# A fused graph-network kernel: VectorE takes the input's layer norm and low halves between the bucket counts and the rest of the slot computation

## The chip, the cores and the metric

The kernel runs on one core of one Trainium2 chip, in one launch. The metric is the device time in microseconds (us) of that launch. TensorE (PE) does the matrix products and transposes, VectorE (DVE), ScalarE (ACT) and GpSimd (POOL) the elementwise work, and SyncE (SP) issues most of the DMAs. Each engine runs its own program in order and waits on semaphores.

## The reference

The input `x` has 1024 nodes of 768 numbers. There are 17408 edges. Four blocks follow each other, each with a residual and a layer norm ahead of it: a graph attention network (two layers), a mixture of experts, a relational graph network (three layers), and a second mixture of experts. The front of the kernel belongs to the first of them:

```python
def gat_layer(x, W, a_s, a_d, b, edge_index, concat):
    h = (x @ W).reshape(n, H, C)                     # 8 heads of 768
    alpha_s = jnp.einsum('nhc,hc->nh', h, a_s)
    alpha_d = jnp.einsum('nhc,hc->nh', h, a_d)
    e = jax.nn.leaky_relu(alpha_s[src] + alpha_d[dst], NEG_SLOPE)
    m = jax.ops.segment_max(e, dst, num_segments=n)
    e = jnp.exp(e - m[dst])
    denom = jax.ops.segment_sum(e, dst, num_segments=n)
    msg = h[src] * (e / (denom[dst] + EPS))[:, :, None]
    return jax.ops.segment_sum(msg, dst, num_segments=n) + b
x = x + _L0_gnn_ref(_layernorm(x, axis=-1), ...)     # two gat layers, 8 heads, then 1
x = x + _L0_ffn_ref(_layernorm(x, axis=-1)[None], ...)[0]
x = x + _L1_gnn_ref(_layernorm(x, axis=-1), ...)
x = x + _L1_ffn_ref(_layernorm(x, axis=-1)[None], ...)[0]
```

## The kernel before, in words

The engine programs are written out by hand, each instruction stands where the code puts it, and semaphores tie the engines together. The change touches the first 70 us of the programs of VectorE and ScalarE. Two lines of work begin there and meet later.

**The products of layer 1.** The input `XL` (128 partitions, 8 tiles of 768) is normalized on VectorE: `BN_STATS` and `BN_AGGR` per tile, a variance row `rstd`, a square root on ScalarE, a reciprocal, and 8 scalings of `XL`. TensorE waits for all 8 (`s_ln`), then transposes in 12 groups (`s_xt_mm`). ScalarE copies each group to its high half `XTh`, and VectorE subtracts that from the group in PSUM and gets the low half `XTl`. Every product of this kernel is three matmuls of high and low halves, so the weights are split too: ScalarE rounds `W1r` to `W1h` (`high_half`), and the difference `W1l` is taken on GpSimd for head 0 and on VectorE for later heads. Then TensorE computes 8 heads, i from 0 to 7, each in 16 groups j from 0 to 15 (two column halves of 8 node tiles) of 18 matmuls. ScalarE takes each group out of PSUM into `HS`. VectorE takes the attention dots `dots(i, t)` of a node tile once its second half is there, from j = 9 on, the last one (t = 7) in the next head; and `W1l` of the next head at j = 9, and at j = 1 of the head itself.

**The adjacency counts.** VectorE makes a key per edge, a one-hot over 24 buckets, a running count by scan (`running`), and the bucket counts `bk`. Two small products on TensorE sum them over the partitions (`s_tot`). The rest of the slot computation turns these into a slot per edge, `row` (`s_row`). GpSimd then writes the edge codes with 136 indirect DMAs, one per column of `row`, into `slots` in DRAM. When the last has landed (`s_scat`), SyncE loads `slots` as records into `recs` (`s_recs`). From head i = FREE = 4 on, TensorE counts the edges with one-hot products between the groups of the layer (`pairs(g)`), from operands that VectorE makes out of `recs` (`hots(g)`). `pairs(0)` stands ahead of group j = 0 of head 4 in TensorE's program, so nothing of head 4 starts before it; `hots(0)` stands on VectorE behind the wait for `recs`, and that behind `dots(3, 6)`.

GpSimd's order is: constants, `W1l` of head 0 (two halves), the wait for `row`, 136 indirect DMAs.

Of the kernel before, what the change touches and what calls it, by code (L numbers as in the profile page):

```python
# [4 lines left out]
fp32 = mybir.dt.float32  # L5
# [9 lines left out]
MULT, ADD, SUB, MAX, MIN = ALU.mult, ALU.add, ALU.subtract, ALU.max, ALU.min  # L15


class Chain:
# [5 lines left out]
    def step(self, ins):  # L24
        self.k += 1
        return ins.then_inc(self.sem, 1)

    def sync(self):
        self.eng.wait_ge(self.sem, self.base + self.k)
# [12 lines left out]
def build(nc, io, out):  # L42
# [3 lines left out]
    NT = N // P  # L46
    KD = D // P
# [7 lines left out]
    NH = N // 2  # L55
# [10 lines left out]
          ('L1_gnn_w_rel2', 'L1_gnn_w_root2', 'L1_gnn_b2'),  # L66
          ('L1_gnn_w_rel3', 'L1_gnn_w_root3', 'L1_gnn_b3')]
    RIN = [io[w].shape[0] for _, w, _ in RG]
    ROUT = [io[w].shape[1] for _, w, _ in RG]
    assert EC * P == E and EC % 2 == 0 and CAP0 == 320  # L70

    ctx = ExitStack()
    with ctx:
        def sb(name, shape, dt=fp32):
            return ctx.enter_context(nc.sbuf_tensor(name, shape, dt))

        def sem(name):
            return ctx.enter_context(nc.semaphore(name))
# [21 lines left out]
        def part(name, at, shape, dt=fp32r):  # L100

            n = 1
            for d in shape:
                n *= d
            assert at + n <= WORDS
            return nc.alloc_sbuf_tensor_at(name, [P] + shape, dt, offset=base + 4 * at)
# [5 lines left out]
        def cut(name, at, shape, dt=fp32):  # L112

            n = 1
            for d in shape:
                n *= d
            assert 4 * at + n * {fp32: 4, i32: 4, u32: 4, bf16: 2, fp16: 2, u16: 2}[dt] <= 4 * WORDS
            t_ = nc.alloc_sbuf_tensor_at(name, [P] + shape, dt, offset=base + 4 * at)
            return t_[(slice(None),) * (1 + len(shape))]


        XTh = part("XTh", 0, [KD, N])
        XTl = part("XTl", 6144, [KD, N])
        XL = cut("XL", 12288, [NT, D])
# [139 lines left out]
        mv = sb("mv", [P, NT, 2])  # L264
        rstd = sb("rstd", [P, NT])
# [19 lines left out]
        s_x = sem("s_x")  # L285
        s_zero = sem("s_zero")
        s_var = sem("s_var")
        s_std = sem("s_std")
        s_ln = sem("s_ln")
        s_xt_mm = sem("s_xt_mm")  # L290
        s_xt_ev = sem("s_xt_ev")
# [4 lines left out]
        s_xt_hi = sem("s_xt_hi")  # L296
# [147 lines left out]
        def bank(b, n=512):  # L444
            return psum[:, b, 0:n]
# [726 lines left out]
        def _(act):  # L1172
            ch = Chain(act, ach)

            def high_half(i, hf):

                act.wait_ge((s_w1a, s_w1b)[hf], i * 16 + 16)
                if i:
                    act.wait_ge(s_h_mm, i * 16 + (hf - 1) * 8)
                act.activation(W1h[:, hf], W1r[:, hf], ACT.Copy).then_inc(s_w1h, 1)  # L1180
            high_half(0, 0)
            high_half(0, 1)
            act.wait_ge(s_var, 1)
            act.activation(rstd[:, :], rstd[:, :], ACT.Sqrt).then_inc(s_std, 1)
            act.wait_ge(s_tot, 3)
            act.activation(b1c[:, :], psum[:, 2, 0:(H1 + 2) * KD], ACT.Copy).then_inc(s_b1_ev, 1)
            for g in range(2 * KD):
                k, hf = g // 2, g % 2
                act.wait_ge(s_xt_mm, g + 1)
                act.activation(XTh[:, k, hf * NH:(hf + 1) * NH], bank(4 + g % 4), ACT.Copy).then_inc(s_xt_hi, 1)  # L1190

            for i in range(H1):
                for j in range(16):
                    hf, t = j // NT, j % NT
# [111 lines left out]
            for g in range(16):  # L1306
                t, c = g // 2, g % 2
                act.wait_ge(s_ac_mm, g + 1)
                act.activation(ACC[:, t, c * HD:(c + 1) * HD], bank(BACK[g % 3], HD), ACT.Copy).then_inc(s_ac_ev, 1)
            for n in range(2 * NT):  # L1310
                hf, s = n // NT, n % NT
# [129 lines left out]
            for g in range(2 * KD):  # L1441
                k, hf = g // 2, g % 2
# [27 lines left out]
        def _(dve):  # L1470
            ch = Chain(dve, dch)
            step, sync = ch.step, ch.sync

            def norm_stats(xv, t):
                for h in range(2):
                    step(dve.bn_stats(stats[:, t, h, :], xv[:, t, h * HD:(h + 1) * HD]))
                sync()
                step(dve.bn_aggr(mv[:, t, :], stats[:, t, :, :]))

            def normalize(xv, o_):  # L1480

                for t in range(NT):
                    norm_stats(xv, t)
                sync()
                dve.tensor_scalar(rstd[:, :], mv[:, :, 1], EPS, None, ADD).then_inc(s_var, 1)
# [22 lines left out]
            step(dve.tensor_copy(bk[:, 0, 1:NBK + 1], running[:, :, EC - 1]))  # L1508
            sync()
            dve.tensor_tensor(bk[:, 2, 0:NBK], bk[:, 0, 1:NBK + 1], bk[:, 0, 0:NBK], SUB).then_inc(s_cnt, 1)  # L1510
            dve.wait_ge(s_tot, 2)

            step(dve.tensor_scalar(bki, bank(1, NBK), float(2 * P - 1), None, ADD))
# [27 lines left out]

            step(dve.tensor_copy(iotah, iota))
            step(dve.tensor_copy(identb[:, :], ident[:, :]))

            dve.wait_ge(s_x, 16)
            normalize(XL, XL)
            dve.wait_ge(s_std, 1)
            step(dve.reciprocal(rstd[:, :], rstd[:, :]))
            sync()
            for t in range(NT):  # L1550
                dve.tensor_scalar(XL[:, t, :], XL[:, t, :], mv[:, t, 0:1], rstd[:, t:t + 1], SUB, MULT).then_inc(s_ln, 1)
            for g in range(2 * KD):
                k, hf = g // 2, g % 2
                d = slice(hf * NH, (hf + 1) * NH)
                dve.wait_ge(s_xt_hi, g + 1)
                dve.tensor_tensor(XTl[:, k, d], bank(4 + g % 4), XTh[:, k, d].bitcast(fp32), SUB).then_inc(s_xt_ev, 1)  # L1556

            step(dve.tensor_tensor(cmp[0:1], iota[0:1, 0:NG].unsqueeze(2).to_broadcast([1, NG, NBK]),
                                   bk[0:1, 4, 0:NBK].unsqueeze(1).to_broadcast([1, NG, NBK]), ALU.is_ge))
# [78 lines left out]
            for a in range(2):  # L1638
                d = slice(a * NT * NH, (a + 1) * NT * NH)
# [163 lines left out]
            for n in range(2 * NT):  # L1803
                hf, s = n // NT, n % NT
# [7 lines left out]
                if s == NT - 1:  # L1812

                    d = slice(hf * NH, (hf + 1) * NH)
# [6 lines left out]
            for g in range(16):  # L1821
                t, hf = g // 2, 1 - g % 2
# [92 lines left out]
            for j in range(6):  # L1915
                m, hf = j // 2, j % 2
# [3 lines left out]
            for n in range(2 * NT):  # L1920

                t, k = n // 2, n % 2
# [10 lines left out]
                t, hf = n // 2, n % 2  # L1933
# [52 lines left out]
            for lay in range(3):  # L1986
# [21 lines left out]
                for half in range(2):  # L2008
# [7 lines left out]
                    for g in range(8 * half, 8 * half + 8):  # L2016
                        t, hf = g // 2, g % 2
# [4 lines left out]
                with dve.Fori(0, R) as r:  # L2022
# [6 lines left out]
                    for half in range(2):  # L2029
# [15 lines left out]
                        for g in range(8 * half, 8 * half + 8):  # L2045
                            t, hf = g // 2, g % 2
# [8 lines left out]
            for g in range(16):  # L2055
                t, hf = g // 2, g % 2
# [62 lines left out]
```

## Time and profile before

| | |
|---|---|
| median of 3 runs | 3764.59 us (3764.3 to 3768.28) |
| profiled execution, its own time | 3770.14 us |
| its span | 3768.4 us |
| PE busy, share of the span | 3318.4 us, 88% |
| DVE busy | 1650.1 us, 44% |
| ACT busy | 1142.5 us, 30% |
| POOL busy | 1099.1 us, 29% |

The span is what the trace covers, and the execution's own time is 1.7 us longer. The profiled execution is 5.5 us above the median of the runs, so differences are worked out inside the trace and then put on the median. A busy PE is not PE at its peak, since matmuls are pipelined. The granted clock in the tables is TensorE's, as a share of 2.4 GHz.

### The profile page before, as it was taken

The page shows a single profiled execution, that of the slowest core. Times are in us where ns is not written, and L with a number is a line of the kernel's source. Part 1 is how long each engine was busy: PE and PEld are TensorE (multiplying, and loading weights), DVE is VectorE, ACT ScalarE, POOL GpSimd, SP SyncE. Part 2 cuts the span into 40 slices and gives each one's busy share as a digit, 9 for nine tenths or more (in the row PEclk, how much of TensorE's full clock was granted, in tenths as well). Part 3 has the DMA queues.
Part 4 walks back from the last instruction along what each step waited for, and adds up shares of the span by engine and source line. Part 5 has one row for each costly group of instructions (what it writes and reads, how often), then busy time and mean ns, then how long its engine had stood idle before and what let it go on. Part 6 is the DMA issues. An engine that isn't in the chain of part 4 may idle for free.

```text
span 3768.4 us, 39442 instructions
## 1 busy us (share of the span) xinstructions
PE 3318.4 (88%) x15269; PEld 2725.6 (72%) x15297; DVE 1650.1 (44%) x2465; ACT 1142.5 (30%) x1611; POOL 1099.1 (29%) x624
## 2 busy tenths in 40 slices
PE   3999993999999999988969982999989999999765
PEld 3998872777788888845435552888879998899664
DVE  7457888888866666452320005111122111221301
ACT  1224444555556565431001112211122211211111
POOL 5740003766676776400010003213211110111000
PEclk9999996999999999988988996999989999999867
DMA  2442233233334443302034324101111110210136
GB/s 96 135 120 83 85 103 139 95 110 97 103 100 144 144 145 109 106 7 76 1 123 155 134 81 160 45 29 51 33 45 52 52 32 20 72 50 32 63 136 225
DMA packets 194150, 337.96 MB, mean 90 GB/s; under 512 B 22004, under 2 KB 129840, under 8 KB 193112
## 3 DMA queue, kind: packets, MB, share of 16 engines
q1 hardware_dynamic: 131544, 282.56, 22.4%
q10 hardware_dynamic: 54272, 36.18, 3.1%
q0 software_dynamic: 8192, 17.32, 1.4%
q8 instruction: 90, 1.47, 0.2%
q14 instruction: 52, 0.43, 0.0%
HBM read 266.08 MB, written 71.57 MB: 90 GB/s over the span
## 4 chain that ended last, share of the span: by engine, by line
PE 68%; DVE 15%; issue 6%; ACT 4%; POOL 4%; DMA 3%; SPq 0%; ACTq 0%; DVEq 0%; POOLq 0%
PE psum L839 31%; PE psum L814 17%; PE psum L1054 4%; DVE junk L1655 3%; PE psum L918 2%; PE psum L919 2%; PE psum L920 2%; PE psum L1006 2%; DVE PMf L1682 2%; POOL RWl L771 1%; PE psum L859 1%; PE psum L992 1%; ACT HBh L1239 1%; DVE PMf L1688 1%; PE psum L1027 1%
## 5 line engine op out<-in xcount | busy, mean ns | idle before, releaser
L771 POOL TENSOR_TENSOR RWl<-RWr,RWh 128x768 fp32r<-128x768 f32 (+1 forms) x80 | 153.8, 1925 | 803.8 <-ACT RWh L1394 803.7
L839 PE MATMUL psum<-RWh,YTl 128*128 128x384 f32 (+1 forms) x1120 | 386.6, 345 | 0.0
L839 PE MATMUL psum<-RWl,YTh 128*128 128x384 f32 (+1 forms) x1120 | 386.6, 345 | 0.0
L839 PE MATMUL psum<-RWh,YTh 128*128 128x384 f32 (+1 forms) x1120 | 386.6, 345 | 0.0
L814 PE MATMUL psum<-AF,HHt 128*128 128x512 f32 x960 | 374.4, 390 | 0.0
L814 PE MATMUL psum<-AF,HLt 128*128 128x512 f32 x960 | 373.9, 389 | 0.0
L692 POOL TENSOR_TENSOR HBl<-HBr,HBh 128x1024 fp32r<-128x1024 f32 x96 | 243.0, 2532 | 274.3 <-ACT HBh L1239 274.3
L839 PE MATMUL psum<-PMh,HBh 128*128 128x512 f32 x768 | 305.6, 398 | 0.3 <-DVE PMl L1694 0.3
L839 PE MATMUL psum<-PMh,HBl 128*128 128x512 f32 x768 | 299.5, 390 | 0.0
L839 PE MATMUL psum<-PMl,HBh 128*128 128x512 f32 x768 | 299.5, 390 | 0.0
L1401 ACT ACTIVATE YTh<-psum 128x512 fp32r<-128x512 f32 x160 | 93.8, 597 | 659.0 <-PE psum L814 562.8
L2050 DVE SCALAR_TENSOR_TENSOR RAt<-psum,inv_r,RAt 128x384 f32<-128x384 f32 (+1 forms) x144 | 92.2, 640 | 427.6 <-PE psum L839 381.2
L839 PE MATMUL psum<-W1h,XTh 128*128 128x384 f32 x768 | 269.5, 351 | 1.7 <-DVE XTl L1556 1.7
L839 PE MATMUL psum<-W1h,XTl 128*128 128x384 f32 x768 | 257.3, 335 | 0.0
L839 PE MATMUL psum<-W1l,XTh 128*128 128x384 f32 x768 | 256.9, 335 | 0.0
L918 PE MATMUL psum<-OTh,W2h 128*128 128x512 f32 x576 | 229.5, 399 | 29.2 <-DVE OTl L1719 28.2
L696 POOL TENSOR_TENSOR W2l<-W2r,W2h 128x768 fp32r<-128x768 f32 x96 | 239.5, 2495 | 23.4 <-ACT W2h L1245 21.9
L919 PE MATMUL psum<-OTl,W2h 128*128 128x512 f32 x576 | 226.7, 394 | 0.0
L920 PE MATMUL psum<-OTh,W2l 128*128 128x512 f32 x576 | 226.3, 393 | 0.0
L1998 DVE TENSOR_TENSOR YTl<-psum,YTh 128x512 fp32r<-128x512 f32 x134 | 90.6, 690 | 300.4 <-ACT YTh L1401 300.4
L839 PEld LDWEIGHTS psum<-RWh,YTl 128*128 128x128 f32 x1120 | 210.3, 188 | 6.2
L839 PEld LDWEIGHTS psum<-RWl,YTh 128*128 128x128 f32 x1120 | 210.3, 188 | 6.2
(291 smaller groups left out, 6544.2 us busy)
## 6 DMA issues: line engine op xcount, KB each, us to landing
HBr<-hs_d SPq DMA_DIRECT2D x96, 512.0 KB, 3.4
W2r<-in_L_gnn_W_dram SPq DMA_DIRECT2D x96, 384.0 KB, 3.1
EW<-in_L_ffn_w_dram SPq DMA_DIRECT2D x24, 1152.0 KB, 9.1
hs_d<-HS ACTq DMA_DIRECT2D x64, 384.0 KB, 2.7
W1r<-in_L_gnn_W_dram SPq DMA_DIRECT2D x16, 1152.0 KB, 7.5
AR<-adj_d SPq DMA_DIRECT2D x18, 1024.0 KB, 5.9
GW<-in_L_ffn_w_dram SPq DMA_DIRECT2D x16, 1152.0 KB, 7.9
RWr<-in_L_gnn_w_rel_dram SPq DMA_DIRECT2D x39, 384.0 KB, 3.1
```

The costliest lines, as they stand in the source:

```text
L692: pool.tensor_tensor(HBl[:, n % 4], HBr[:, n % 2], HBh[:, n % 4].bitcast(fp32), SUB).then_inc(s_hl, 1)
L696: pool.tensor_tensor(W2l[:, m % 3, :], W2r[:, m % 2, :], W2h[:, m % 3, :].bitcast(fp32), SUB).then_inc(s_w2l, 1)
L771: pool.tensor_tensor(RWl[:, k, 0:fo], RWr[:, k % 2, 0:fo], RWh[:, k, 0:fo].bitcast(fp32), SUB).then_inc(s_rwl, 1)
L814: mm = pe.matmul(o_, l, r, start=(j == 0), stop=(j == len(pairs) - 1))
L839: mm = pe.matmul(o_, l, r, start=(j == 0), stop=(j == n - 1))
L918: pe.matmul(bank(o_), wh, oh, start=first, stop=False)
L919: pe.matmul(bank(o_), wh, ol, start=False, stop=False)
L920: mm = pe.matmul(bank(o_), wl, oh, start=False, stop=last)
L1054: mm = pe.matmul(bank(2 + 2 * (m % 2) + n, CAP0), w[:, k, m * P:(m + 1) * P], DT[:, k, :], start=(k == 0), stop=(k == KD - 1))
L1401: act.activation(YTh[:, n, :], bank(n % 4), ACT.Relu if root and lay else ACT.Copy).then_inc(s_yh, 1)
L1655: step(dve.tensor_tensor_reduce(junk_, mk[:, t, :], row_, 1.0, 3 * NEG, ADD, MAX, mx[:, 0, t:t + 1]))
L2050: dve.scalar_tensor_tensor(o_, bank(4 + g % 4, fh), inv_r[:, t:t + 1], o_, MULT, ADD).then_inc(s_z_ev, 1)
```

## The change

On VectorE the block from the wait for `x` (s_x) to the last `XTl` now stands right behind the bucket counts (`s_cnt`), and the rest of the slot computation, with `row`, `iotah` and `identb`, behind it. On ScalarE the first rounding of weights, `high_half(0, 0)`, moves behind the square root and the copy `b1c`, and the second, `high_half(0, 1)`, behind the 12 copies `XTh`. No instruction is added or taken away; the programs of TensorE, GpSimd and SyncE are the same. In the diff the block that moves is cut where its lines only repeat.

```diff
@@ ScalarE @@
-            high_half(0, 0)
-            high_half(0, 1)
             act.wait_ge(s_var, 1)
             act.activation(rstd[:, :], rstd[:, :], ACT.Sqrt).then_inc(s_std, 1)
             act.wait_ge(s_tot, 3)
             act.activation(b1c[:, :], psum[:, 2, 0:(H1 + 2) * KD], ACT.Copy).then_inc(s_b1_ev, 1)
+            high_half(0, 0)
             for g in range(2 * KD):
                 k, hf = g // 2, g % 2
                 act.wait_ge(s_xt_mm, g + 1)
                 act.activation(XTh[:, k, hf * NH:(hf + 1) * NH], bank(4 + g % 4), ACT.Copy).then_inc(s_xt_hi, 1)
+            high_half(0, 1)
@@ VectorE @@
             dve.tensor_tensor(bk[:, 2, 0:NBK], bk[:, 0, 1:NBK + 1], bk[:, 0, 0:NBK], SUB).then_inc(s_cnt, 1)
-            dve.wait_ge(s_tot, 2)
...
-            step(dve.tensor_scalar(bk[:, 8, 0:NBK], bk[:, 7, 0:NBK], -1.0, None, ADD))
-            sync()
-            step(dve.tensor_tensor(running, running, bk[:, 8, 0:NBK].unsqueeze(2).to_broadcast([P, NBK, EC]), ADD))
...
-            dve.scalar_tensor_tensor(row, sloti[:, 2, :], float(NCH), sloti[:, 1, :], MULT, ADD).then_inc(s_row, 1)
-
-            step(dve.tensor_copy(iotah, iota))
-            step(dve.tensor_copy(identb[:, :], ident[:, :]))
-
             dve.wait_ge(s_x, 16)
             normalize(XL, XL)
             dve.wait_ge(s_std, 1)
...
                 dve.tensor_tensor(XTl[:, k, d], bank(4 + g % 4), XTh[:, k, d].bitcast(fp32), SUB).then_inc(s_xt_ev, 1)
+
+            dve.wait_ge(s_tot, 2)
...
+            dve.scalar_tensor_tensor(row, sloti[:, 2, :], float(NCH), sloti[:, 1, :], MULT, ADD).then_inc(s_row, 1)
+
+            step(dve.tensor_copy(iotah, iota))
+            step(dve.tensor_copy(identb[:, :], ident[:, :]))
```

VectorE's program before, from the bucket counts `bk` on; the rows of the layer norm (`stats`, `mv`) go on behind it:

```order
L1510 TENSOR_TENSOR bk<-bk 128x24
L1513 TENSOR_SCALAR bki<-psum 128x24
...
L1524 SCALAR_TENSOR_TENSOR bk<-bk 128x24
L1526 TENSOR_SCALAR bk<-bk 128x24
L1528 TENSOR_TENSOR running<-running,bk 128x3264
L1530 TENSOR_TENSOR running<-running,onehot 128x3264
L1532 TENSOR_REDUCE slotf<-running 128x136
...
L1540 SCALAR_TENSOR_TENSOR row<-sloti 128x136
L1542 CAST iotah<-iota 128x1024
L1543 CAST identb<-ident 128x128
L1476 BN_STATS stats<-XL 128x6 x2
```

VectorE's program after the change, from the same instruction on (line numbers are those of the changed kernel):

```order
L1510 TENSOR_TENSOR bk<-bk 128x24
L1476 BN_STATS stats<-XL 128x6 x2
...
L1485 TENSOR_SCALAR rstd<-mv 128x8
L1514 RECIPROCAL rstd<-rstd 128x8
L1517 TENSOR_SCALAR XL<-XL,mv,rstd 128x768 x8
L1522 TENSOR_TENSOR XTl<-psum,XTh 128x512 x12
L1526 TENSOR_SCALAR bki<-psum 128x24
...
L1541 TENSOR_TENSOR running<-running,bk 128x3264
L1543 TENSOR_TENSOR running<-running,onehot 128x3264
L1545 TENSOR_REDUCE slotf<-running 128x136
...
L1553 SCALAR_TENSOR_TENSOR row<-sloti 128x136
```

The norm and the low halves have moved ahead of everything that leads to `row`; what follows `identb` (the row `cmp` and on) stands in the same place as before.

ScalarE's program at its start, as a difference:

```order
-L1180 ACT_TABLE_LOAD
-L1180 ACTIVATE W1h<-W1r 128x2304 x2
-L1184 ACT_TABLE_LOAD
-L1184 ACTIVATE rstd<-rstd 128x8
-L1186 ACTIVATE b1c<-psum 128x60
-L1190 ACTIVATE XTh<-psum 128x512 x12
+L1182 ACT_TABLE_LOAD
+L1182 ACTIVATE rstd<-rstd 128x8
+L1184 ACTIVATE b1c<-psum 128x60
+L1180 ACTIVATE W1h<-W1r 128x2304
+L1189 ACTIVATE XTh<-psum 128x512 x12
+L1180 ACTIVATE W1h<-W1r 128x2304
```

The two roundings `W1h`, which GpSimd's two subtractions `W1l` wait for, now stand behind `b1c` and behind the last `XTh`; one of the two table loads has gone.

## Rows read from the trace of the kernel before

**Rows 1.** Waits of the first 500 us: waiting group, releaser, us, times, longest

```profile
PE psum L830 <- DVE XL L1551: 36.4, 1, 36.4
...
PE psum L859 <- DVE D L1604: 3.2, 7, 1.7
```

**Rows 2.** Timeline to 28 us: start, duration, engine, line, operation [idle before]

```profile
16.32 2.12 ACT L1180 ACTIVATE W1h<-W1r 128x2304 fp32r<-128x2304 f32 x1 [14.22 <-DMA W1r<-in_L_gnn_W_dram]
...
17.36 0.18 DVE L1513 TENSOR_SCALAR bki<-psum 128x24 int32<-128x24 f32 x1 [1.21 <-PE psum L814]
...
18.52 10.04 POOL L682 TENSOR_TENSOR W1l<-W1r,W1h 128x2304 fp32r<-128x2304 f32 x2 [15.59 <-ACT W1h L1180]
18.54 5.08 DVE L1524 SCALAR_TENSOR_TENSOR bk<-bk 128x24 f32<-128x24 f32 x1
...
23.65 4.95 DVE L1526 TENSOR_SCALAR bk<-bk 128x24 f32<-128x24 f32 x1
```

**Rows 3.** DMA issues of the first 60 us: KB, us to landing

```profile
XL<-in_x_dram SPq DMA_DIRECT2D x1, 3072.0 KB, 10.7
```

**Rows 4.** Timeline from 42 to 87 us

```profile
42.50 0.30 DVE L1540 SCALAR_TENSOR_TENSOR row<-sloti 128x136 int32<-128x136 int32 x1
...
43.10 1.36 POOL L686 DMA_INDIRECT slots<-code,row  x1 [14.54 <-DVE row L1540]
...
43.45 1.01 DVE L1476 BATCH_NORM_STATS2 stats<-XL 128x6 f32<-128x384 f32 x2
...
52.95 0.20 ACT L1186 ACTIVATE b1c<-psum 128x60 f32<-128x60 f32 x1
...
53.31 5.00 DVE L1551 TENSOR_SCALAR XL<-XL,mv,rstd 128x768 f32<-128x768 f32 x8
53.68 1.16 POOL L686 DMA_INDIRECT slots<-code,row  x1 [0.30 <-issue]
...
62.94 4.46 ACT L1190 ACTIVATE XTh<-psum 128x512 fp32r<-128x512 f32 x8 [0.26 <-PE psum L830]
...
68.36 2.44 DVE L1558 TENSOR_TENSOR cmp<-iota,bk 1x2208 f32<-1x2208 f32 x1
68.50 0.45 PE L839 MATMUL psum<-W1h,XTh 128*128 128x384 f32 x1 [1.74 <-DVE XTl L1556]
...
81.25 5.18 DVE L1567 MEMSET A_r<- 128x6144 uint32 x1 [1.23 <-issue]
```

**Rows 5.** The 136 indirect DMAs: ns min/median/max, first and last start

```profile
L686 POOL DMA_INDIRECT slots<-code,row x136: 963/967/2729, 43.1 to 242.1; - x136
```

**Rows 6.** Busy us of those DMAs by stretch (count), granted clock, DMA share

```profile
98.00:126.00 28.00, 22.82 (x18) 1.00 0.53 135
126.00:148.00 22.00, 16.82 (x18) 1.00 0.37 117
```

**Rows 7.** Timeline of POOL, two of the indirect DMAs

```profile
122.65 2.73 POOL L686 DMA_INDIRECT slots<-code,row  x1 [0.31 <-issue]
...
210.12 1.44 POOL L686 DMA_INDIRECT slots<-code,row  x1 [5.70 <-issue]
```

**Rows 8.** Load of the records, the first work on it, and the chain's first `pairs` product

```profile
244.20 0.34 SPq L480 DMA_DIRECT2D recs<-slots  x1
...
DMA to landing us min/median/max: 1.8/1.8/1.8
...
267.80 0.25 DVE L1616 TENSOR_SCALAR recs<-recs 128x184 int32<-128x184 int32 x1
...
270.13 0.81 PE psum L859 x3
```

**Rows 9.** TensorE after a long idle time, and by stretch: busy us, granted clock

```profile
627.95 2.04 PE L814 MATMUL psum<-PS,ones 128*128 128x512 f32 x2 [54.27 <-POOL PS L714]
...
632.00:634.00 2.00, 2.00 (x8) 0.72 0.00 0
...
58.00:59.00 1.00, 0.63 (x3) 1.00 0.01 0
```

More of the change, by code:

```diff
@@ L1510, in _ @@
             dve.tensor_tensor(bk[:, 2, 0:NBK], bk[:, 0, 1:NBK + 1], bk[:, 0, 0:NBK], SUB).then_inc(s_cnt, 1)
+            dve.wait_ge(s_x, 16)
+            normalize(XL, XL)
+            dve.wait_ge(s_std, 1)
+            step(dve.reciprocal(rstd[:, :], rstd[:, :]))
+            sync()
+            for t in range(NT):
+                dve.tensor_scalar(XL[:, t, :], XL[:, t, :], mv[:, t, 0:1], rstd[:, t:t + 1], SUB, MULT).then_inc(s_ln, 1)
+            for g in range(2 * KD):
+                k, hf = g // 2, g % 2
+                d = slice(hf * NH, (hf + 1) * NH)
+                dve.wait_ge(s_xt_hi, g + 1)
+                dve.tensor_tensor(XTl[:, k, d], bank(4 + g % 4), XTh[:, k, d].bitcast(fp32), SUB).then_inc(s_xt_ev, 1)
             dve.wait_ge(s_tot, 2)
@@ L1543, in _ @@
             step(dve.tensor_copy(identb[:, :], ident[:, :]))
[L1545 to L1548, printed above, removed]
-            sync()
[L1550 to L1556, printed above, removed]
             step(dve.tensor_tensor(cmp[0:1], iota[0:1, 0:NG].unsqueeze(2).to_broadcast([1, NG, NBK]),
```

## The prediction

> **What bounds the kernel now.** I read the chain of work that ended last, then the timeline of its first 300 us, then the waits, then GpSimd's row of indirect DMAs. TensorE carries the time: its largest wait of the first 500 us is 36.4 us for the scaled `XL`, and it waits only 3.2 us for the one-hot operands of the edge counts [rows 1]. Its first product of layer 1 starts at 68.50 [rows 4]; from there it runs four heads, waits its longest 1.7 us for those operands [rows 1] and starts `pairs(0)` at 270.13 [rows 8], so the four heads end at 268.4. The reader is to see that a second line runs beside it. `row` is finished at 42.50 + 0.30 = 42.80 [rows 4], the 136 indirect DMAs start from 43.1 to 242.1 [rows 5], the records are issued at 244.20 and land 1.8 us later, at 246.0, and VectorE takes them up at 267.80, when the fourth head lets it [rows 8]. So the records lie ready for 267.80 - 246.0 = 21.8 us. That is all the room there is: the products may come up to 21.8 us earlier, if the records don't come later. The change moves both.
>
> **TensorE's side.** VectorE finishes the counts at 17.36 - 1.21 = 16.15 [rows 2]. `XL` lands 10.7 us after its issue, and that stands in SyncE's queue ahead of the load of `W1r` that ScalarE had by 16.32 [rows 2, 3], so the norm can start at once. From its first statistics to the first scaling it takes 53.31 - 43.45 = 9.86 us, the square root on ScalarE included [rows 4]: scaling starts at 26.0 and would end, 5.00 us later, at 31.0.
>
> Here a lock comes in. Before the change GpSimd's two subtractions `W1l` ran from 18.52 for 10.04 us, and in just that time two VectorE instructions on 24 elements a partition took 5.08 and 4.95 us, where another takes 0.18 [rows 2]. A VectorE instruction that meets such a subtraction stands still until it is over. Now ScalarE rounds `W1h` behind `b1c`; that one starts 52.95 - 43.45 = 9.5 us after the first statistics and takes 0.20 [rows 4], so rounding, 2.12 us [rows 2], runs from 25.85 to 28.0. GpSimd subtracts from 28.0, or 28.5 once the scaling then running is over, for 5.02 us. The remaining four or five scalings wait. I take the whole 5.0 us: of the two instructions that stood still one is the same kind as the scalings (`tensor_scalar`, SBUF to SBUF, float32). Bounds: 0 and 5.0. `XL` is ready at 36.0. From there to the first product is 68.50 - (53.31 + 5.00) = 10.2 us [rows 4], so it starts at 46.2, 22.3 us earlier. `W1l(0,0)` is there at 33.5, ahead of it. TensorE then comes to head 4 at 268.4 - 22.3 = 246.1.
>
> **The records' side.** The last `XTl` ends and the slot computation starts at 46.1 (before, `cmp` started at 68.36, 0.14 ahead of the products). ScalarE's last `XTh` ends at 62.94 + 4.46 = 67.40 before, 1.1 us ahead of the products [rows 4], so now at 45.1; `high_half(0, 1)` ends at 47.2, and GpSimd's second subtraction runs from about 47.3 to 52.4. VectorE is then among the small instructions: the two that stood still start 18.54 - 17.36 = 1.2 us behind `bki` [rows 2], now 47.3. So it stands again until 52.4. The rest, with both passes over `running`, took from 23.65 + 4.95 = 28.60 to 42.80, 14.2 us: `row` is ready at 66.6, which is 23.8 us later. Before, the same two subtractions cost this chain 10 us too, so the change saves it nothing: it moves behind 9.86 + 5.0 + 10.2 us of norm and transposes, and one lock of 5 us lies in that part now.
>
> The train of indirect DMAs starts 23.8 us later. Its length was 199.0 us for 135 steps [rows 5]. It is stretched where VectorE takes dots and `W1l`: 18 of them are busy 22.82 us in such a stretch and 16.82 in a quiet one, so a round costs 6.0 us [rows 6]. Before, three rounds (heads 0 to 2) fell into the train; the fourth began after 247 (a round comes every 50 us). Now the fourth round, from about 224 to 246, falls in as well, without its last subtraction, which stands behind `pairs(0)` and costs 2.73 - 0.97 = 1.8 [rows 5, 7]: +4.2. The scalings no longer lie beside the train, -0.2: the one DMA that met their start took 1.16 instead of 0.97 us [rows 4, 5]. So the last DMA starts at 242.1 + 23.8 + 4.0 = 269.9.
>
> By that row the 5.0 us of scalings cost the train 0.2. The Trainium skill, in "SBUF — State Buffer", section "A bandwidth-pool intuition that's wrong (but worth ruling out)", has GpSimd unable to write DMA descriptors while a VectorE instruction in a two-port mode runs, until that one ends. By that rule the train would have lost most of 5 us to the scalings before and would get it back now, and the forecast would be some 4.8 us lower; the trace does not agree with it here.
>
> From the last DMA's start to the records' landing is 246.0 - 242.1 = 3.9 us, and from VectorE's first work on them to `pairs(0)` 270.13 - 267.80 = 2.3 [rows 8]: 269.9 + 3.9 + 2.3 = 276.1. Before it was 270.13. **The meeting point comes 6.0 us later**, and TensorE, there since 246.1, waits 30 us. Bounds of this term by the locks: 5.0 less for each that doesn't bite.
>
> **The clock.** Behind a wait of 54.27 us TensorE restarted at 627.95 at half its clock, 1.2 GHz, and was back at 2.4 GHz at about 633.1 (0.72 over 632 to 634) [rows 9]. That is 5.1 us at half speed, 2.6 lost. Behind the 36.4 us at the kernel's start the rows grant full clock, 1.00 [rows 9]. A new wait of 30 us has these two as ends, 0 and 2.6. I take 2.0, since the 36 us stretch is the first of the execution and the new one, like the other, follows long work.
>
> **What costs nothing.** `high_half(0, 1)` and its subtraction end at 52.4 and are wanted at group 8, 46.2 + 25 = 71. The dots of head 0 are ready from about 75, while VectorE does `cmp` and the two memsets until about 86, at much the same time as before (the second memset ends at 81.25 + 5.18 [rows 4]); its `W1l` of head 1 is then done at about 90.5 and wanted at 96.1. That cover is 5.6 us; past it TensorE waits, but only inside its 30 us. SyncE's queue holds the loads for head 5 behind the records; they come no later against head 4 than before.
>
> **Sum.** +6.0 + 2.0 = +8.0 us. The trace's span would go from 3768.4 to 3776.4, the median from 3764.6 to **3772.6 us**. Within 0.2%, 7.5 us, is about what a measurement of this kernel can't tell from no change, so the forecast lies just over the edge: 0.21% slower.
>
> **The rivals.**
> - *One lock bites, not two.* The scalings go on beside GpSimd, or the second subtraction falls beside the reduction, and VectorE doesn't stand. For it: only instructions with a small count were seen standing. Against it: one of them is a `tensor_scalar` [rows 2]. +3.0, 3767.6 us.
> - *The other side: no lock bites.* `row` comes at 56.6, the meeting at 266.1, 4.0 us earlier than before, and the clock takes 2: -2.0, 3762.6 us. It turns on the delay of `row`: below 15.8 us (23.8 - 8.0) the change gains. Rows 2 speak against it.
> - *The train is shorter in its new place.* The 5.7 us pause ahead of one DMA at 210.12 [rows 7] was an accident of DMA traffic and doesn't come back: +8.0 - 5, 3767.6 us. The same price has a train that the scalings had slowed by their whole 5.0 us, against which the one DMA at 53.68 speaks [rows 4]; the two share this rival, the second with 0.02. (That is the rule of "SBUF — State Buffer" in the Trainium skill, above.)
> - *The train is stretched more*, since in head 0 the dots of six tiles now come in one run behind the memsets, and small instructions and DMAs meet oftener: +4, 3776.6 us.
> - *The room is enough after all*, and the products keep their 22.3 us: this asks for records 30 us earlier than I find, 3742 us.
>
> **How the numbers follow.** Forecast 0.58, one lock 0.14, no lock 0.05, shorter train 0.09, longer train 0.11, gain kept 0.03. The forecast's own range is 3769.5 to 3775.5, from the clock's bounds and 1 us each way on the train. Slower by over 0.2% takes two thirds of the forecast, 0.38, and the longer train: 0.49. Faster by over 0.2% is the kept gain and a little of the no-lock case: 0.04. The rest is 0.47. The range leaves out the kept gain, the no-lock case and half of the longest trains: 3766 to 3778.
>
> **What the changed profile would show.** First product at 46.2 (41 if the scalings aren't locked); a scaling of about 5.5 us; a small `bk` instruction of about 5 us near 47; `row` at 66.6; first indirect DMA at 66.9, the last at 270; TensorE's wait for the one-hot operand 30 us instead of 1.7; half clock from about 276 on. The forecast is wrong if the train ends before 265 or after 275, or if TensorE's wait there is below 15 us.

## The result

The changed kernel is slower. Its median over 5 runs is 3786.93 us (3779.05 to 3788.94), that of the kernel before over 5 runs 3766.21 us; the ratio is 1.0045, interval 1.0025 to 1.0064. A second comparison on another occasion, 8 runs against 24, gave 3782.08 against 3769.52 us: 1.0033, interval 1.0022 to 1.0044, some 12.4 us. The two intervals overlap, and the second is the narrower. I had forecast +8.0 us and a range up to 3778. The direction was right and so was the place of the loss; the size was too small, and the first median lies outside the range. The shift of the larger comparison, 12.4 us on the 3764.6 that I started from, would be 3777.0, just inside it.

In the profiled executions the span went from 3768.4 to 3780.2 us, so 11.8 us.

The chain of events of the front, in the timeline of the changed kernel (start, duration, engine, line, operation [idle before <- releaser]). They answer to [rows 2, 4]:

```profile
16.14 1.01 DVE L1476 BATCH_NORM_STATS2 stats<-XL 128x6 f32<-128x384 f32 x2
...
26.00 9.52 DVE L1517 TENSOR_SCALAR XL<-XL,mv,rstd 128x768 f32<-128x768 f32 x8
27.93 5.41 POOL L682 TENSOR_TENSOR W1l<-W1r,W1h 128x2304 fp32r<-128x2304 f32 x1 [25.00 <-ACT W1h L1180]
...
45.50 0.44 PE L839 MATMUL psum<-W1h,XTh 128*128 128x384 f32 x1 [1.74 <-DVE XTl L1522]
...
46.49 5.14 POOL L682 TENSOR_TENSOR W1l<-W1r,W1h 128x2304 fp32r<-128x2304 f32 x1 [13.15 <-ACT W1h L1180]
46.53 5.13 DVE L1537 SCALAR_TENSOR_TENSOR bk<-bk 128x24 f32<-128x24 f32 x1
...
66.17 0.30 DVE L1553 SCALAR_TENSOR_TENSOR row<-sloti 128x136 int32<-128x136 int32 x1
...
66.77 1.36 POOL L686 DMA_INDIRECT slots<-code,row  x1 [15.14 <-DVE row L1553]
```

Both locks are there: the 8 scalings took 9.52 us instead of 5.00, beside the first subtraction, and one small `bk` instruction stood for 5.13 us beside the second. The first product came at 45.50 (forecast 46.2, before 68.50), `row` at 66.47 (forecast 66.6, before 42.80).

The train of indirect DMAs, which answers to [rows 5], and the meeting of the two lines, which answers to [rows 8]:

```profile
L686 POOL DMA_INDIRECT slots<-code,row x136: 963/967/7212, 66.8 to 274.3; - x136
...
246.15 1.12 POOL L686 DMA_INDIRECT slots<-code,row  x1 [3.02 <-issue]
```

```profile
276.41 0.34 SPq L480 DMA_DIRECT2D recs<-slots  x1
278.29 0.26 DVE L1616 TENSOR_SCALAR recs<-recs 128x184 int32<-128x184 int32 x1 [31.86 <-DMA recs<-slots]
...
280.39 1.89 PE L859 MATMUL psum<-D,S 128*128 128x512 bf16 x4 [33.37 <-DVE D L1604]
```

The train is 207.5 us long instead of 199.0, VectorE now waits 31.86 us for the records (it used to find them ready), and TensorE stands 33.37 us for the one-hot operand. It had gained 23.0 us at its first product and meets the records 10.3 us later than before. It came to head 4 at 280.39 - 33.37 = 247.0, 21.5 us sooner than before: 1.5 us of the 23.0 went at the front, where the granted clock was 0.50 from about 46.4 to 49.8, and the wait covers them. Then its clock behind the wait. These are stretches of the changed kernel (us, PE busy, granted clock), to be set against [rows 9]:

```profile
280.00:282.00 2.00, 1.60 (x5) 0.50 0.00 0
282.00:284.00 2.00, 2.00 (x7) 0.50 0.00 0
284.00:286.00 2.00, 2.00 (x9) 0.67 0.03 8
286.00:288.00 2.00, 2.00 (x12) 1.00 0.37 123
```

After the long wait TensorE ran at 1.2 GHz until about 285.3, 4.9 us, half of which is lost: 2.5 us. The first transposes behind layer 1 show the sum, before (the first line) and after:

```profile
561.75 3.41 PE L880 MATMUL psum<-identb,MN 128*128 128x128 bf16 x32 [6.91 <-DVE MN L1644]
```

```profile
574.55 3.57 PE L880 MATMUL psum<-identb,MN 128*128 128x128 bf16 x32 [6.92 <-DVE MN L1644]
```

That is 12.8 us, 10.3 + 2.5. From here on the two kernels are the same program. Two executions of the changed kernel, 574.55 and 574.68 us here, end at 3780.2 and 3786.8: what set these two apart by 6.6 us lies behind the part that the change touches. The start of these transposes is therefore a closer measure than one time. Its shift against the kernel before lies, for the changed kernel and the eight kernels below whose time was measured over several runs, inside the interval of the measured time each time (from -17.1 to +12.8 us).

### The profile page after: what moved, and what is told of

It is laid out like the page before. It is cut to its first block, busy times and chain, and to the rows that moved or that the text cites. A ratio compares the mean times of both kernels' runs of the same rounds, so it can differ in the third digit from the quotient of the medians.

```text
span 3780.2 us, 39469 instructions
## 1 busy us (share of the span) xinstructions
PE 3323.8 (88%) x15297; PEld 2726.3 (72%) x15297; DVE 1650.1 (44%) x2465; ACT 1140.5 (30%) x1610; POOL 1111.8 (29%) x624
## 4 chain that ended last, share of the span: by engine, by line
PE 63%; DVE 14%; POOL 8%; issue 7%; ACT 4%; DMA 3%; ACTq 0%; SPq 0%; DVEq 0%; POOLq 0%
PE psum L839 26%; PE psum L814 17%; PE psum L1054 4%; POOL slots L686 4%; DVE junk L1655 3%; PE psum L918 2%; PE psum L919 2%; PE psum L920 2%; PE psum L1006 2%; DVE PMf L1682 2%; POOL RWl L771 1%; PE psum L859 1%; PE psum L992 1%; PE psum L1027 1%; ACT HBh L1239 1%
## 5 line engine op out<-in xcount | busy, mean ns | idle before, releaser
L839 PEld LDWEIGHTS psum<-RWh,YTh 128*128 128x128 f32 x1120 | 210.3, 188 | 6.0
```

The costliest lines, as they stand in the source:

```text
L839: mm = pe.matmul(o_, l, r, start=(j == 0), stop=(j == n - 1))
```

## The experiments

What was open was the train: why 207.5 us and not 203. By its rows the busy time of the 136 DMAs grew by 11.2 us, from 153.5 to 164.7, and a pause in it shrank by 2.7, from the 5.70 us of [rows 7] to the 3.02 us above. Of the 11.2 the new fourth round of dots has 3.9, near my 4.0. The round of head 0, which was there before, has 7.1 more than it had, and that I had not counted. Its new feature is one indirect DMA of 7.21 us, 6.2 more than usual; the one behind it, beside `W1l`, takes 3.19 us where it took 2.17. GpSimd's rows of the changed kernel, and VectorE's of the same time:

```profile
78.36 0.97 POOL L686 DMA_INDIRECT slots<-code,row  x1 [0.30 <-issue]
79.63 7.21 POOL L686 DMA_INDIRECT slots<-code,row  x1 [0.30 <-issue]
87.15 3.19 POOL L686 DMA_INDIRECT slots<-code,row  x1 [0.30 <-issue]
```

```profile
73.61 5.18 DVE L1567 MEMSET A_r<- 128x6144 uint32 x1 [1.35 <-issue]
80.02 5.18 DVE L1567 MEMSET A_r<- 128x6144 uint32 x1 [1.23 <-issue]
85.12 0.90 DVE L1585 CUSTOM_DVE_ANT_0 dots_junk<-HS,a_bc 128x768 f32<-128x768 f32 x1
...
86.05 0.96 DVE L1587 CUSTOM_DVE_ANT_0 dots_junk<-HS,a_bc 128x768 f32<-128x768 f32 x1
...
86.94 2.55 DVE L1576 TENSOR_TENSOR W1l<-W1r,W1h 128x2304 fp32r<-128x2304 f32 x1
```

The long one begins 0.39 us ahead of the second memset and ends with the dots behind it. In the kernel before an indirect DMA begins 0.39 us ahead of the same memset too, and takes its usual time:

```profile
80.86 0.97 POOL L686 DMA_INDIRECT slots<-code,row  x1 [0.30 <-issue]
```

There the first dots come 11 us behind the memset, not at once. So either this neighbourhood makes it long, or its place in the train (the tenth), or an accident.

**again.** The changed kernel once more; no edit.

> The changed kernel once more, on one chip with the others. What is open is why the train of 136 indirect DMAs took 207.5 us (66.8 to 274.3) where I forecast 203. Theory A: it belongs to the new place of the train, which now lies beside VectorE's run of dots in head 0 and beside ScalarE's stores, so the train is again 206 to 209 us long, with one indirect DMA of about 7 us near 80, and pairs(0) starts at 280 +- 1.5. Theory B: the 7.2 us DMA and the pauses are accidents of one execution; then the train is 203 +- 1.5 and pairs(0) starts at 276. Time against the kernel before: +10 to +20 us by A, +6 to +10 by B.

Ratio 1.0033 (1.0022 to 1.0044). Train from 66.9 to 274.4, one indirect DMA of 7.22 us at 79.71, `pairs(0)` at 280.56. Not an accident: theory A. The front repeats to 0.2 us.

**vector_part.** VectorE's half of the change alone.

```diff
@@ ScalarE, against the changed kernel @@
+            high_half(0, 0)
+            high_half(0, 1)
             act.wait_ge(s_var, 1)
...
-            high_half(0, 0)
...
-            high_half(0, 1)
```

> Only VectorE's half of the change; ScalarE rounds the first weights at 16 and 19 us as before, so GpSimd's two subtractions (18.5 to 28.6) fall beside the BN statistics. Theory (locks and train): the statistics read one operand and don't stand still, the scalings and the slot computation meet no subtraction; first product at 41, row at 56.5, the train 10 us earlier than in the changed kernel, pairs(0) at 270 +- 2, TensorE's wait there about 28 us and its clock halved after it. Time +2 to +6 us against before. Rival (every VectorE instruction stands still beside a subtraction): the statistics stand for 10 us, first product at 51, row at 66, pairs(0) at 280, time +12 us or more. Rival (the records don't bound): time -25 us.

Ratio 1.0026 (1.0016 to 1.0036), +9.8 us; `pairs(0)` at 274.21, first product at 44.71. Both were forecast some 4 us too early, and the time, at +2 to +6, too low. The statistics indeed ran at full pace beside the subtraction, but the small `rstd` instruction behind them did not:

```profile
23.95 0.97 DVE L1476 BATCH_NORM_STATS2 stats<-XL 128x6 f32<-128x384 f32 x2
24.95 0.21 DVE L1478 BATCH_NORM_AGGREGATE mv<-stats 128x2 f32<-128x12 f32 x1
25.20 3.78 DVE L1485 TENSOR_SCALAR rstd<-mv 128x8 f32<-128x8 f32 x1
```

Two statistics take 0.97 us here and 0.96 or 0.97 where GpSimd is idle, and `rstd` took 3.78 us instead of 0.17, to the end of the subtractions at 28.95. So among the instructions seen here it is a matter of kind: `tensor_scalar` from SBUF to SBUF and the `scalar_tensor_tensor` with two SBUF operands stand, the statistics don't. The Trainium skill says as much in "SBUF — State Buffer", "Who interferes with whom": a VectorE instruction with at most one SBUF input, outside the modes that use both ports, doesn't contend with GpSimd, and `tensor_scalar` is among those that can enter such a mode. The trace agrees on both counts: 0.97 us for the statistics, 3.78 for the `tensor_scalar`. The long indirect DMA was there again (7.22 us at 73.88, 0.40 ahead of the memset). `pairs(0)` came 6.2 us sooner than in the changed kernel with `row` 5.75 us sooner: the records carry nearly all of it.

**scalar_part.** ScalarE's half of the change alone, VectorE's order as before.

```diff
@@ ScalarE, against the kernel before @@
-            high_half(0, 0)
-            high_half(0, 1)
...
+            high_half(0, 0)
...
+            high_half(0, 1)
```

> Only ScalarE's half of the change; VectorE's order is that of before. Theory (the records' line bounds): row is ready at about 33, as no subtraction meets the slot computation, but GpSimd must do the second subtraction first, which now waits for the rounding behind the last XTh; the train starts at about 70, 27 us later than before, and pairs(0) comes at 281 +- 3, though row was 10 us earlier. The first product comes at about 64 (one scaling stands 5 us). Time +11 to +18 us against before. Rival (products bound): first product 4.5 us earlier and the time 4.5 us lower.

Ratio 1.0043 (1.0027 to 1.0058), +16 us from only 4 runs; `pairs(0)` at 278.19, and by the transposes behind layer 1, at 572.75, the loss is 11 us. Here `row` was ready at 33.04, 9.8 us sooner than before, and the train yet began 28 us later, because GpSimd's second subtraction stood ahead of it:

```profile
45.48 5.41 POOL L682 TENSOR_TENSOR W1l<-W1r,W1h 128x2304 fp32r<-128x2304 f32 x1 [42.54 <-ACT W1h L1180]
64.57 6.34 POOL L682 TENSOR_TENSOR W1l<-W1r,W1h 128x2304 fp32r<-128x2304 f32 x1 [13.68 <-ACT W1h L1180]
...
71.09 1.18 POOL L686 DMA_INDIRECT slots<-code,row  x1 [0.18 <-issue]
```

The products were 4.9 us earlier and the time rose: what sets it is when the train begins, not when `row` or the products do. GpSimd begins it behind both, `row` and its own second subtraction. In the changed kernel these were done at 66.5 and 51.6, so there `row` is what holds it.

**w1l_on_vector.** The kernel before, with head 0's low halves of the weights on VectorE.

```diff
@@ GpSimd @@
-            for hf in range(2):
-                pool.wait_ge(s_w1h, hf + 1)
-                pool.tensor_tensor(W1l[:, hf], W1r[:, hf], W1h[:, hf].bitcast(fp32), SUB).then_inc(s_w1l, 1)
@@ VectorE, behind the 8 scalings @@
+            dve.wait_ge(s_w1h, 1)
+            dve.tensor_tensor(W1l[:, 0], W1r[:, 0], W1h[:, 0].bitcast(fp32), SUB).then_inc(s_w1l, 1)
@@ VectorE, behind the last XTl @@
+            dve.wait_ge(s_w1h, 2)
+            dve.tensor_tensor(W1l[:, 1], W1r[:, 1], W1h[:, 1].bitcast(fp32), SUB).then_inc(s_w1l, 1)
```

> The kernel before with one edit: the two subtractions W1l of head 0 are done by VectorE (the first between the scalings and the XTl, the second behind the last XTl), none by GpSimd. Theory (GpSimd's two subtractions cost VectorE's chain 10 us of standing still): row at 33 instead of 42.8, the train starts 9.7 us earlier and has 20 us of room, XL is ready 9.7 us earlier, the first product comes at 59.5 (0.7 us lost to the subtraction, the rest of it in VectorE's idle time ahead of XTh), pairs(0) at about 261. Time -8 to -9.5 us. Rival (VectorE would have stood for another reason in that time): row at 42 or later and the time +0.7 to +3 us.

Ratio 0.9978 (0.9967 to 0.9988), -8.3 us: faster than the kernel before. First product at 58.47, `pairs(0)` at 261.41 (expected 59.5 and 261). The first indirect DMA:

```profile
33.32 1.36 POOL L683 DMA_INDIRECT slots<-code,row  x1 [30.39 <-DVE row L1537]
```

It starts 9.8 us sooner with no other change to the slot computation. That measures the two locks in the kernel before at 9.8 us. They lay on both lines at once, and taking them out is what the change could have gone for.

**memset_later.** The changed kernel, memsets of `A_r` moved.

```diff
@@ VectorE @@
-            for n in range(2):
-                dve.memset(A_r[:, n * NBK * N // 2:(n + 1) * NBK * N // 2], 0).then_inc(s_added, 1)
...
                     if i and j == 1:
                         low_half(i, 1)
+                    if i in (1, 2) and j == 2:
+                        n = i - 1
+                        dve.memset(A_r[:, n * NBK * N // 2:(n + 1) * NBK * N // 2], 0).then_inc(s_added, 1)
```

> The changed kernel with the two memsets of A_r moved into VectorE's idle time of heads 1 and 2. In the changed kernel one indirect DMA takes 7.2 us at 79.7: it runs beside the second memset, right behind which the first dots stand ready. Theory (the run memset, dots, W1l without a gap holds GpSimd out): that DMA is 0.97 us again, the dots of head 0 keep pace with TensorE, the train is 201 to 203 us instead of 207.5, pairs(0) at 274 to 276, time 5 to 6 us lower than the changed kernel's, +6 to +10 against before. Rival (the long DMA belongs to the train's tenth place or to the stores): the train stays at 207 us and the time at +13.

The row of its train:

```profile
L686 POOL DMA_INDIRECT slots<-code,row x136: 963/967/2726, 67.1 to 266.9; - x136
```

The long one is gone and the train is 199.8 us, 7.7 shorter than in the changed kernel; `pairs(0)` came at 273.09 and the transposes behind layer 1 at 566.51, 8.0 us sooner. The train and `pairs(0)` came out a little lower than I expected (201 to 203, 274 to 276). In time the ratio is 1.0015 (1.0001 to 1.0030), some +6 us, at the lower end of the forecast; its 10 runs spread from 3763.11 to 3785.96, so the traces tell more than the times here. My sum of the prediction fits this kernel once one thing that it lacked is taken off: 199.0, plus 4.0 for the fourth round of dots, less 2.6 because the pause of 5.70 us [rows 7] is 3.09 us now, is 200.4.

**memset_at_dots.** The kernel before, with its second memset directly ahead of the first dots of head 0.

```diff
@@ VectorE @@
-            for n in range(2):
-                dve.memset(A_r[:, n * NBK * N // 2:(n + 1) * NBK * N // 2], 0).then_inc(s_added, 1)
+            dve.memset(A_r[:, 0:NBK * N // 2], 0).then_inc(s_added, 1)
...
+                    if i == 0 and j == 9:
+                        dve.wait_ge(s_h_ev, 9)
+                        dve.memset(A_r[:, NBK * N // 2:NBK * N], 0).then_inc(s_added, 1)
                     if j >= 9:
                         dots(i, j - 9)
```

> The kernel before with its second memset of A_r moved to directly ahead of the first dots of head 0, behind the wait for its first tile. Theory (gapless run): an indirect DMA of 5 to 7 us appears beside this memset, where the kernel before had 0.97 us in the memset and 1.6 us in the dots; the train ends at about 248 instead of 243, still inside its room of 21.8 us, so pairs(0) stays at 270 and the time is the same. Rival (place in the train or stores): no DMA above 3 us in head 0, and the train ends at 243.

```profile
98.02 0.97 POOL L686 DMA_INDIRECT slots<-code,row  x1 [0.30 <-issue]
99.29 7.13 POOL L686 DMA_INDIRECT slots<-code,row  x1 [0.30 <-issue]
106.72 3.19 POOL L686 DMA_INDIRECT slots<-code,row  x1 [0.31 <-issue]
```

VectorE had the memset from 99.60 to 104.78 and the dots from 104.69 on. The long DMA appears where the memset was put, at the 44th place of the train instead of the tenth, in a kernel that never had it. The train grew to 203.9 us, its last DMA started at 246.9, inside its room, and `pairs(0)` came at 270.75, against 270.13 before. One execution, 3775.92 us against a median of 3769.68, is no measurement of the time; its transposes behind layer 1 start at 562.56, against 561.75. So the condition is shown, by taking it away and by making it: beside a memset with the dots ready right behind it, one indirect DMA lasts through both. Why it does is not shown; beside the first memset, with nothing ready behind it, the DMAs keep their 0.97 us.

**pairs_later.** The changed kernel, the edge-count products spread over the 54 groups from (head 4, group 10) on.

```diff
@@ groups_at @@
-            return range((i - FREE) * PER + j * PER // 16, (i - FREE) * PER + (j + 1) * PER // 16)
+            n = (i - FREE) * 16 + j - 10
+            if n < 0:
+                return range(0)
+            m = (H1 - FREE) * 16 - 10
+            return range(n * NG // m, (n + 1) * NG // m)
@@ VectorE @@
-                    if i == FREE and j == 0:
+                    if i == FREE and j == 10:
```

> The changed kernel with the 92 edge-count products beginning at group 10 of head 4 instead of group 0, and spread over the 54 groups that remain; VectorE waits for the records there too. Theory (all of the 22.9 us that the products are earlier is lost in the wait for the records): TensorE goes on at full clock into head 4, reaches group 10 at about 277 and waits under 5 us there, so the 33 us wait and the half clock are gone. What follows is then bound by VectorE (some 271 us of one-hot operands, sums, dots and W1l behind the records, against 250 us of TensorE), so layer 1 ends at 560 +- 4 instead of 575 and the time is -4 to +2 against before. Rival (the delay has another cause): the time stays at +10 or more.

Ratio 1.0009 (0.9996 to 1.0022): not to be told from the time of before, but not as I had it. TensorE still stopped for 20 us, the first edge-count product came at 298.07, and the transposes behind layer 1 at 566.64. The rows of ScalarE and SyncE name what I had overlooked:

```profile
278.94 0.34 SPq L484 DMA_DIRECT2D recs<-slots  x1
...
281.67 0.99 SPq L464 DMA_DIRECT2D W1r<-in_L_gnn_W_dram  x2
```

```profile
289.08 2.12 ACT L1184 ACTIVATE W1h<-W1r 128x2304 fp32r<-128x2304 f32 x1 [16.83 <-DMA W1r<-in_L_gnn_W_dram]
```

The load of head 5's weights stands in SyncE's queue behind the wait for the train, and ScalarE, in order, stands 16.83 us for it. In the prediction I passed over this with "they come no later against head 4 than before", which holds only as long as head 4 itself waits for the records.

**pairs_later_queue.** The same with SyncE's wait moved.

```diff
@@ SyncE @@
-                if i == FREE:
+                if i == FREE + 1:
                     sp.wait_ge(s_scat, 16 * EC)
                     sp.dma_start(recs[:, 0, :], ...).then_inc(s_recs, 16)
```

> As pairs_later (the changed kernel with the edge-count products from group 10 of head 4 on), and SyncE's wait for the indirect DMAs with the load of the records moved behind its loads for heads 4 and 5. In pairs_later SyncE stood in that wait until 278.9, and the attention rows of head 4 and the weights W1r of head 5 stood behind it, so ScalarE waited for W1r until 289 and TensorE stopped for 20 us all the same. Theory (that queue order was the stop): those loads are issued at about 250, ScalarE rounds at 270, TensorE goes through to group 10 of head 4 at 277 and waits 3 to 7 us for the records (ready at 281); layer 1 ends at 556 to 562 instead of 567 (575 in the changed kernel), time -6 to 0 against before. Rival (the wait for the records is the stop in itself): the first edge-count product stays near 298.

Ratio 0.9981 (0.9971 to 0.9991), -7.3 us; the products of head 4 run on and TensorE waits 7.9 us at group 10 instead of 20.1, the first edge-count product is at 285.98, the transposes behind layer 1 at 555.38 (expected 556 to 562; 574.55 in the changed kernel, 561.75 before). The order of the change, with a later meeting and SyncE's loads ahead of it, is faster than before. So the loss lay at the meeting, and of the 23 us gained at the first product 6.4 are left behind layer 1. Where the rest goes is not shown in full: I expected VectorE to bound that part, no run tests it, and no run has these two edits in the kernel before. Two prices are in the trace. The records were issued at 282.00 instead of 276.41, as VectorE's `W1l` and first dots of head 4 now fall beside the train as well. And the clock did not stay full, as I had expected in pairs_later: behind the wait of 7.9 us it was 0.50 until about 291.8.

**w1l_pairs_later** and **all_edits.** Both have the order of the change with the edits of w1l_on_vector and memset_later and a later start of the edge counts; the second also has SyncE's wait moved and starts at group 8.

```diff
@@ all_edits against w1l_pairs_later @@
-            n = (i - FREE) * 16 + j - 10
+            n = (i - FREE) * 16 + j - 8
...
-            m = (H1 - FREE) * 16 - 10
+            m = (H1 - FREE) * 16 - 8
...
-                    if i == FREE and j == 10:
+                    if i == FREE and j == 8:
...
-                if i == FREE:
+                if i == FREE + 1:
                     sp.wait_ge(s_scat, 16 * EC)
```

> The order of the change with three edits together: head 0's W1l on VectorE (first one between scalings and XTl, second behind XTl), the memsets of A_r in heads 1 and 2, the edge-count products from group 10 of head 4 on. Theory: no lock, first product at 42, row at 60, train about 201 us, records at 266, and TensorE gets to group 10 of head 4 at 273 without a wait; VectorE's 271 us behind that end layer 1 at about 552 to 556. Time -6 to -10 us against before, about the same as the kernel before with W1l on VectorE alone. Rival (TensorE bounds the rest): layer 1 ends at 535 and the time is -20 us or less.

> w1l_pairs_later with SyncE's wait moved in the same way and the edge-count products from group 8 of head 4 on: the order of the change, head 0's W1l on VectorE, memsets in heads 1 and 2. Theory: first product at 41, records ready at 269, TensorE at group 8 of head 4 at 267, so it waits 3 to 5 us; VectorE's 271 us from there bound the rest and layer 1 ends at 542 to 550 (562 before, 555 with W1l on VectorE alone). Time -12 to -20 us against before, the fastest of all. Rival (VectorE's work behind the records is longer than I count, and gives all back): layer 1 ends at 555 and the time is -8 us.

The first gave 0.9980 (0.9970 to 0.9991), as expected in time, though TensorE waited 11.7 us for the one-hot operand where I expected no wait: as in pairs_later ScalarE stood for head 5's weights, here 8.42 us. The second gave **0.9945 (0.9930 to 0.9959), 3750.86 us against 3770.35**, the fastest kernel of the study. TensorE's waits in its first 500 us (us in total, times, longest); below them the changed kernel's line that answers to L860:

```profile
PE psum L860 <- DVE D L1607: 9.3, 17, 3.3
PE psum L831 <- DVE XL L1518: 8.5, 1, 8.5
```

```profile
PE psum L859 <- DVE D L1604: 34.7, 6, 33.4
```

Its first product is at 41.14 and the transposes behind layer 1 at 544.62, 17.1 us sooner than before; w1l_on_vector alone has them at 553.59, 8.2 us sooner. How the other 9 us fall to the other edits no run tells apart.

## Why the prediction was wrong

- *What bounds: two lines and 21.8 us of room between them.* Right. vector_part, scalar_part and memset_later each moved the train and moved `pairs(0)` with it; memset_at_dots made it 5 us longer inside the room, and `pairs(0)` moved by 0.6.
- *The two locks.* Right: 4.5 us (9.52 - 5.00) and 4.9 (5.13 less the usual 0.2) for the 5.0 each that I took. That every VectorE instruction stands still was too wide: in vector_part the statistics don't. The rival with one lock and the one with none are out.
- *The first product and `row`.* Right within 0.7 us. TensorE came to head 4 at 247.0 for the forecast 246.1, since its clock fell at the front as well.
- *The train: +4.0 us.* This is the step that failed. It measured +8.5. The fourth round of dots was there, and right in size. Missing was head 0's own round, which I had left as it was and which grew by 7.1 us: the second memset with ready dots right behind it makes one indirect DMA 6.2 us longer, and the `W1l` in the same run makes the next one 1.0 longer. I had seen that VectorE would do the memsets until 86 and find the dots of head 0 waiting, and counted it as cover that costs nothing, because TensorE didn't wait for them; I didn't ask what the gapless run does to GpSimd beside it. The rival "the train is stretched more" named this run of dots, and gave it +4 and a chance of 0.11: it is the case that came. It had the place right, not the memset.
- *The pause, taken as it was.* Also wrong, the other way: it shrank by 2.7 us and hid part of the miss. The rival "the train is shorter in its new place" called it an accident of DMA traffic. It isn't: in all twelve traces it stands ahead of the 114th DMA, 5.70 us long in the kernel before and 3.0 to 3.6 in the others, memset_at_dots with the front in the old order among them.
- *The scalings and the rule that I set aside.* In the prediction one DMA of 1.16 us spoke against the rule of the Trainium skill ("SBUF — State Buffer", section "A bandwidth-pool intuition that's wrong (but worth ruling out)"). w1l_on_vector bears that out for the scalings: the four DMAs that start beside them take 1.21, 0.96, 0.96 and 0.96 us. But those rows say nothing of a memset with dots behind it.
- *The clock: 2.0 us.* 2.5 by the rows; the upper end was 2.6.
- *The sum.* With the train's 8.5 instead of 4.0 the sum is +12.5, and the trace has +12.8 behind layer 1 and 12.4 us in the larger comparison. The first median lay a further 8 us up. The two profiled executions show that 6.6 us can come from the part of the kernel that isn't changed; that this is what moved the median is not shown. My range made no room for it.

## What to carry to other kernels

When two lines meet, work out both: the room of the one that waits (here 21.8 us for the records) is the most that the other can gain, and a reordering that feeds one line from the other's time spends it twice. Look at what stands beside a long train of indirect DMAs on GpSimd, since dots and subtractions of VectorE that newly fall there lengthen it, and a memset with dots right behind it does so by more than the two apart. And before moving a piece of work out of the way, see whether another engine's help for it is what slows both: here two subtractions moved from GpSimd to VectorE, which does each in half the time, gained 8 us without any reordering.

## What the runs showed of the hardware

- A memset of 128x6144 `uint32` on VectorE leaves the indirect DMAs at 0.97 us if nothing is ready behind it, and one lasts 7.1 to 7.2 us if the dots are. It is there in all six traces, of five kernels, with this neighbourhood (7.21, 7.22, 7.22, 7.13, 7.19 and 7.20 us); in the other six no indirect DMA takes over 3.3 us.
- The train has a pause that no other engine explains, always ahead of its 114th DMA: 5.70 us before, 3.0 to 3.6 us in the eleven other traces. What causes it, and why it was longest before, stays open.
- A short wait can cost the clock as much as a long one. Behind 33.4 us the clock was 0.50 for 4.9 us, and in all_edits, behind 3.3 us, it was 0.50 from 269.4 to about 275.2.
